# Gated cross-attention and two mixture-of-experts rounds: the first two up products of each round on unscaled transposed rows, with a centred Wv times Wo

**Profile.** The page is one execution under the profiler, slowest core; times in us unless marked ns, Lnnn a source line. Parts: engine busy times, 40 slices in busy tenths (PEclk is TensorE's granted clock), DMA queues, the critical chain, the costliest instruction groups (busy, mean ns, idle before and its releaser), DMA issues.

```text
span 116.9 us, 2316 instructions; the slowest of 8 cores (115.8 to 116.9 us)
## 1 busy us (share of the span) xinstructions
PE 108.9 (93%) x819; PEld 104.9 (90%) x819; DVE 84.3 (72%) x216; ACT 68.5 (59%) x152; POOL 47.5 (41%) x60
## 2 busy tenths in 40 slices
PE   5979899799999999999999999999999999999940
PEld 5958799699988999999999999969999999999930
DVE  0532999856678728969985888763896988588892
ACT  4012547995599778987857646322575754544530
POOL 7542506984099899998314216210000000000220
PEclk9999999999999999999999999999999999999999
DMA  2989999999999300000000000000000000000002
GB/s 52 228 230 284 291 323 290 252 254 296 289 331 330 115 8 0 0 0 6 0 0 0 6 0 0 0 0 0 8 0 0 0 0 6 0 0 3 0 0 90
DMA packets 7077, 10.79 MB, mean 92 GB/s; under 512 B 1029, under 2 KB 2970, under 8 KB 7066
## 3 DMA queue, kind: packets, MB, share of 16 engines
q1 hardware_dynamic: 6922, 10.64, 31.9%
q10 hardware_dynamic: 144, 0.02, 0.1%
HBM read 10.39 MB, written 0.26 MB: 91 GB/s over the span
## 4 chain that ended last, share of the span: by engine, by line
PE 72%; DVE 8%; DMA 7%; ACT 4%; issue 3%; POOL 1%; SPq 1%; POOLq 1%; ACTq 0%; DVEq 0%
PE ps L956 50%; DMA y_raw<-ctxT 7%; PE ps L1036 5%; PE ps L1070 4%; PE ps L976 4%; PE ps L1057 3%; PE ps L1074 2%; PE ps L1017 1%; ACT prob L517 1%; ACT sg L583 1%; PE ps L1213 1%; DVE acc L901 1%; DVE yk L660 1%; DVE ps L813 1%; DVE xT_lo L794 1%
## 5 line engine op out<-in xcount | busy, mean ns | idle before, releaser
L455 POOL TENSOR_TENSOR w_lo<-w_raw,w_hi 128x512 fp32r<-128x512 f32 x22 | 27.8, 1293 | 16.5 <-ACT w_hi L494 16.5
L801 DVE SCALAR_TENSOR_TENSOR h_lo<-ps,colp,h_hi 128x256 fp32r<-128x256 f32 x32 | 14.0, 478 | 8.8 <-ACT h_hi L575 8.7
L583 ACT ACTIVATE sg<-ps,colp 128x256 f32<-128x256 f32 x32 | 13.4, 472 | 7.2 <-PE ps L956 7.0
L575 ACT ACTIVATE h_hi<-ps,colp 128x256 fp32r<-128x256 f32 x32 | 13.5, 474 | 7.0 <-PE ps L956 6.6
L956 PE MATMUL ps<-h_hi,w_hi 128*128 128x256 f32 x64 | 16.9, 287 | 0.1
L956 PE MATMUL ps<-xT_hi,w_hi 128*128 128x256 f32 x64 | 17.0, 287 | 0.0
L956 PE MATMUL ps<-xT_hi,w_lo 128*128 128x256 f32 x64 | 16.7, 283 | 0.0
L956 PE MATMUL ps<-h_hi,w_lo 128*128 128x256 f32 x64 | 16.5, 279 | 0.0
L475 POOL TENSOR_TENSOR a_lo<-aa,a_hi 128x256 fp32r<-128x256 f32 x2 | 1.5, 742 | 33.5 <-ACT a_hi L594 33.4
L956 PE MATMUL ps<-w_hi,a_hi 128*128 128x256 f32 x56 | 14.5, 280 | 0.0
L956 PE MATMUL ps<-w_lo,a_hi 128*128 128x256 f32 x56 | 14.4, 280 | 0.0
(11 more groups left out here) (144 smaller groups left out, 240.3 us busy)
## 6 DMA issues: line engine op xcount, KB each, us to landing
w_raw<-w_ffn SPq DMA_DIRECT2D x22, 256.0 KB, 9.6
y_raw<-ctxT SPq DMA_DIRECT2D x3, 400.0 KB, 9.3
wa<-w_att SPq DMA_DIRECT2D x3, 256.0 KB, 7.0
yn_raw<-ctx SPq DMA_DIRECT2D x1, 672.0 KB, 12.9
yn_raw<-ctx SPq DMA_DIRECT2D x1, 576.0 KB, 12.8
y_raw<-ctxT SPq DMA_DIRECT2D x1, 402.0 KB, 11.0
wa<-w_att SPq DMA_DIRECT2D x1, 320.0 KB, 7.0
x_in<-x SPq DMA_DIRECT2D x1, 256.0 KB, 3.3
```

The lines of the kernel that those rows point to most:

```text
L455: nc.gpsimd.tensor_tensor(w_lo[s][:, mat(m)], w_raw[s][:, mat(m)], f(w_hi[s][:, mat(m)]), ALU.subtract).then_inc(w_split_lo[s], 1)
L575: nc.scalar.activation(h_hi[:, n % 2, c, :], ps[:, H_BANKS[n % 3], c * TOK:c * TOK + TOK], ACT.Identity, bias=colp[:, BU + C * k + c:BU + ...
L583: nc.scalar.activation(sg[:, n % 2, c, :], ps[:, G_BANKS[n % 2], c * TOK:c * TOK + TOK], ACT.Silu, bias=colp[:, BG + C * k + c:BG + C * k ...
L801: nc.vector.scalar_tensor_tensor(out=h_lo[:, n % 2, c, :], in0=ps[:, H_BANKS[n % 3], c * TOK:c * TOK + TOK], scalar=colp[:, BU + C * k + c ...
```

**Old kernel.**

| what | value |
|---|---|
| time, median of 3 runs | 119.09 us (118.79 to 119.43) |
| profiled execution, its own time | 118.71 us |
| its span, slowest core (core 2) | 116.9 us |
| spans of the 8 cores | 115.8 to 116.9 us |
| granted clock of the cores | 0.989 to 1.000 |
| busy TensorE / VectorE / ScalarE / GpSimd | 93% / 72% / 59% / 41% |
| chain that ended last: TensorE / VectorE / DMA / ScalarE | 72% / 8% / 7% / 4% |
| TensorE products recorded at line 956, share of that chain | 50% |

**Computes.**

```python
x = x + tanh(g_xattn) * xattn(layernorm(x), ctx)          # 8 heads are not split: one softmax over 1601 keys
xf = layernorm(x)
for j in range(2):                                         # two rounds
    gate = xf @ router_W[j] + router_b[j]
    ids = top_k(gate + gate_bias[j], 2)
    weights = softmax(where(selected(ids), gate, -inf))
    h = xf @ exp_Wup + exp_bup                             # 6 experts, 256 x 256
    h = silu(h @ exp_Wg + exp_bg) * h
    combined = sum_e weights_e * (h @ exp_Wdown + exp_bdown)
    s = xf @ share_Wup + share_bup                         # 2 shared units
    s = silu(s @ share_Wg + share_bg) * s
    y = xf + combined + sum(s @ share_Wdown + share_bdown)
    xf = y * rsqrt(mean(y * y) + EPS) * norm_w[j]
x = x + tanh(g_ffn) * xf
```

**Modification.** Wv times Wo (with its bias row) gets its row mean taken off, and two more columns that hold the mean; x is centred by its own mean. The attention's sum x2c is then free of a mean, and its mean is kept apart (mean2). Each round transposes raw rows (x2c, or acc of round one), copies and splits them (xr_hi, xr_lo; in round two times the norm's weight), and runs units 0 and 1's up products and the router's gates on them. The reciprocal roots are spread over the partitions by a matmul with the identity, copied to root_rows, and multiply the two up products in PSUM; the router's sums take the root as a scalar. The other units use the normalised rows as before, transposed between the halves of unit 1's up product.

```diff
+def in_sbuf(r, k):
+    return k in (SHARED[0], UNITS - 1) or (r > 0 and k == 0)
 def activations(r, k):
-    if k == UNITS - 1:
+    if k == UNITS - 1 or (r > 0 and k == 0):
         return aa[:]
...
 # GpSimd
-for t in range(TILES): ln_root(1, t)
+for t in range(TILES): norm_root(0, t)
...
 # ScalarE, attention
-nc.scalar.copy(wvo_hi[:], ps[:, VO_BANK, :]...).then_inc(wvo_act, 1)
 sets_high(1, 3)
+act.wait_ge(w_mean, 1)
+for c in range(C):
+    nc.scalar.activation(wvo_hi[:, c, 0:D], ps[:, VO_BANK, c * D:c * D + D], ACT.Identity, bias=wneg[:, c:c + 1])
+nc.scalar.activation(wvo_hi[:, :, D:D + 2], wneg[:].unsqueeze(2).broadcast_to([P, C, 2]), ACT.Identity, scale=-1.0)
...
-sets_high(5, 11)
+sets_high(5, 8)
...
 # ScalarE, rounds
+def root_row(r):
+    act.wait_ge(root_mm, TILES * (r + 1))
+    nc.scalar.copy(root_rows[:], ps[:, ROOT_BANK, 0:TOK]).then_inc(root_act, 1)
-LATER = [14, 15, 17, 18, 19, 20, 21, 22, 22]
+LATER = [12, 14, 16, 18, 19, 20, 21, 22, 22]
 for r in range(ROUNDS):
+    raw_high(r)
+    for t in range(TILES): squares(r, t)
+    if r == 0: sets_high(8, 9)
+    root_row(r)
     for t in range(TILES): input_high(r, t)
-    if r == 0: sets_high(11, 13)
+    if r == 0: sets_high(9, 10)
     after_up(r, 0)                    # unit 0's h_hi; for units 0 and 1 it waits for h_scaled
     if r == 0:
         for t in range(TILES): keep_attended(t)
-        sets_high(13, 14)
+        sets_high(10, 12)
...
 # VectorE, attention
 nc.vector.tensor_tensor(ps[:, VO_BANK, :], ps[:, VO_BANK, :], bo_rows[:], ALU.add).then_inc(wvo_sum, 1)
+nc.vector.tensor_reduce(wmean[:], ps[:, VO_BANK, :]..., AX.X, ALU.add)
+nc.vector.tensor_scalar(wneg[:], wmean[:], -1.0 / D, None, ALU.mult).then_inc(w_mean, 1)
...
 residual(1)
-variance(1)
-normed(0)
-normed(1)
...
 # VectorE, rounds
+def scale_up(r, k):
+    n = UNITS * r + k
+    dve.wait_ge(h_mm, n + 1)
+    if k == 0: dve.wait_ge(root_act, r + 1)
+    both = ps[:, H_BANKS[n % 3], 0:C * TOK].rearrange("p (c n) -> p c n", c=C)
+    nc.vector.tensor_tensor(both, both, root_rows[:].unsqueeze(1).broadcast_to([P, C, TOK]), ALU.mult).then_inc(h_scaled, 1)
 for r in range(ROUNDS):
+    raw_high(r)
+    for c in range(C): raw_low(r, c)
...
+    for t in range(TILES): normed_state(r, t)
+    gate_columns(r)
+    scale_up(r, 0)
     for t in range(TILES): input_low(r, t)
+    scale_up(r, 1)
     h_low(r, 0)
-    selected(r)
+    h_low(r, 1)
+    compared(r)
     for k in range(UNITS):
-        if k < UNITS - 1 and k != 3:
+        if k < UNITS - 1 and k != 3 and not unscaled(k + 1):
             h_low(r, k + 1)
         if k == SHARED[0]:
+            gate_difference(r)
+        activated(r, k)
+        if k == SHARED[0]:
             activated_low(r, 0)
-        activated(r, k)
-        if k == 0:
-            gate_difference(r)
...
 # TensorE
 attention_out(1)
-keep_warm(WARM_NORM + WARM_GAP, SCORE[1][1])
-input_transposes(0, 0)
-keep_warm(WARM_GAP, SCORE[1][1])
-input_transposes(0, 1)
+raw_transposes(0, 0)
+keep_warm(2 * WARM_GAP, SCORE[1][1])
+raw_transposes(0, 1)
...
+def turned_roots(r):
+    if r == 0: pe.wait_ge(mean_done, TILES)
+    for t in range(TILES):
+        pe.wait_ge(ms_pool, TILES * r + t + 1)
+        nc.tensor.matmul(ps[:, ROOT_BANK, t * P:t * P + P], root[:, t:t + 1].broadcast_to([P, P]), ident[:], start=True, stop=True)
+def first_up(r):                       # unit 0's up product, each block as soon as its half of xr is there
...
 # gate(r, k): the bank of the unit two before
-if unit in (SHARED[0], UNITS - 1):
+if in_sbuf(round_, unit):
     pe.wait_ge(g_act, C * (n - 1))
 else:
     pe.wait_ge(a_dve, C * down_index(round_, unit) + C)
...
 for r in range(ROUNDS):
     if r:
-        keep_warm(WARM_NORM, H_BANKS[UNITS * r % 3])
-        for t in range(TILES): input_transposes(r, t)
-    gates_of_high(r, 0)
-    gates_of_low(r, 0)
-    up(r, 0)
-    gates_of_high(r, 1)
-    gates_of_low(r, 1)
+        keep_warm(WARM_GAP, H_BANKS[UNITS * r % 3])
+        for t in range(TILES): raw_transposes(r, t)
+    first_up(r)
+    for t in range(TILES):
+        gates_of_high(r, t)
+        gates_of_low(r, t)
+    turned_roots(r)
+    up(r, 1, [0])
+    for t in range(TILES): input_transposes(r, t)
+    up(r, 1, [1])
+    up(r, 2)
     for k in range(UNITS):
-        if k < UNITS - 1:
+        if UNSCALED <= k < UNITS - 1:
             up(r, k + 1)
         if k == 4: router_weights(r)
         gate(r, k)
         if k >= 3: down(r, late_unit(k))
```

More of the change, by code:

```diff
@@ L79 @@
 BG = BU + C * UNITS
-NCOL = BG + C * UNITS
+BW = BG + C * UNITS
+NCOL = BW + C
 R_RB = 0
@@ L256, in build @@
         wT = sb("wT", [P, TOK], F32R)
+        xr_hi = sb("xr_hi", [P, C, TOK], F32R)
+        xr_lo = sb("xr_lo", [P, C, TOK], F32R)
+        root_rows = sb("root_rows", [P, TOK])
         assert place[0] <= end, (place[0], end)
@@ L324, in attended, with turned, raw, unscaled @@
         def attended(t):
-            return ps[:, OUT_BANK[t], TOK:TOK + D]
-        def turned(t):
-            return ps[:, XS_BANKS[t], 0:D].rearrange("p (c n) -> p c n", c=C)
+            return ps[:, OUT_BANK[t], 0:D + 2]
+        def turned(r, t):
+            return ps[:, XS_BANKS[r][t], 0:D].rearrange("p (c n) -> p c n", c=C)
+        def raw(r, c):
+            return ps[:, XS_BANKS[r][c], 0:TOK]
+        def unscaled(k):
+            return k < UNSCALED
+        def in_sbuf(r, k):
+            return k in (SHARED[0], UNITS - 1) or (r > 0 and k == 0)
         def activations(r, k):
-            if k == UNITS - 1:
-                return aa
+            if k == UNITS - 1 or (r > 0 and k == 0):
+                return aa[:]
             bank = G_BANKS[(UNITS * r + k) % 2]
@@ L409, in _, with ln_root @@
             pool.wait_ge(half_done, 1)
-            def ln_root(n, t):
-                pool.wait_ge(ln_var, TILES * n + t + 1)
-                nc.gpsimd.tensor_tensor(rstd[:, n, t:t + 1], var[:, n, t:t + 1], half[:], ALU.pow).then_inc(ln_rs, 1)
+            def ln_root(t):
+                pool.wait_ge(ln_var, t + 1)
+                nc.gpsimd.tensor_tensor(rstd[:, 0, t:t + 1], var[:, 0, t:t + 1], half[:], ALU.pow).then_inc(ln_rs, 1)
             for t in range(TILES):
-                ln_root(0, t)
+                ln_root(t)
             nc.gpsimd.memset(tri[:], 0.0).then_inc(zeroed, 1)
@@ L459, in _, with norm_root @@
                 set_low(s, m)
+            def norm_root(q, t):
+                pool.wait_ge(sq_act, TILES * q + t + 1)
+                if q:
+                    pool.wait_ge(y_norm, TILES * (q - 1) + t + 1)
+                nc.gpsimd.tensor_tensor(root[:, t:t + 1], sums[:, t:t + 1], half[:], ALU.pow).then_inc(ms_pool, 1)
             for t in range(TILES):
-                ln_root(1, t)
+                norm_root(0, t)
             pool.wait_ge(u_mm, TILES)
@@ L572, in after_up @@
                 wait(act, g_mm, n - 1)
-                act.wait_ge(h_mm, n + 1)
+                if unscaled(k):
+                    act.wait_ge(h_scaled, UNSCALED * r + k + 1)
+                else:
+                    act.wait_ge(h_mm, n + 1)
                 for c in range(C):
@@ L600, in activated_high, with squares, raw_high @@
                     nc.scalar.copy(a_hi[:, m % 3], activations(r, k)).then_inc(a_act, C)
[L602 to L606, removed]
-            LATER = [14, 15, 17, 18, 19, 20, 21, 22, 22]
-            for r in range(ROUNDS):
+            def squares(q, t):
+                act.wait_ge(eps_done, 2 if q else 1)
+                if q:
+                    act.wait_ge(y_dve[t], DOWNS * q)
+                else:
+                    act.wait_ge(o_x2, t + 1)
+                source = acc if q else x2c
+                nc.scalar.activation(sq[:, t, :], source[:, t, :], ACT.Square, scale=1.0 / float(np.sqrt(D)), accum_out=sums[:, t:t + 1]).then_inc(sq_act, 1)
+            def raw_high(r):
+                act.wait_ge(xr_mm, C * r + 1)
+                if r:
+                    nc.scalar.activation(xr_hi[:, 0, :], raw(r, 0), ACT.Identity, scale=colp[:, BW:BW + 1]).then_inc(xr_act, 1)
+                else:
+                    nc.scalar.copy(xr_hi[:, 0, :], raw(r, 0)).then_inc(xr_act, 1)
+            def root_row(r):
+                act.wait_ge(root_mm, TILES * (r + 1))
+                nc.scalar.copy(root_rows[:], ps[:, ROOT_BANK, 0:TOK]).then_inc(root_act, 1)
+            LATER = [12, 14, 16, 18, 19, 20, 21, 22, 22]
+            for r in range(ROUNDS):
+                raw_high(r)
+                for t in range(TILES):
+                    squares(r, t)
+                if r == 0:
+                    sets_high(8, 9)
+                root_row(r)
                 for t in range(TILES):
@@ L636, in _ @@
                         sets_high(LATER[k], LATER[k + 1])
-                for t in range(TILES):
-                    squares(r, t)
+            for t in range(TILES):
+                squares(ROUNDS, t)
         @block.vector
@@ L668, in _ @@
```

(144 more changed lines are left out.)

85 lines of the change are left out of this document (42 added, 43 removed).

**After the run.** The kernel now needs 4.6% more time.

The changed kernel takes 124.39 us (median of 6, 124.07 to 125.70) against 119.09 us before: ratio 1.0455, 95% interval 1.0407 to 1.0504, so 5.3 us slower.

The account below looks back on a forecast made before the run. TensorE was taken to bound the changed stretch. With the 1.8 us earlier start already counted, 2.9 us were booked lost at round one's unit 2 gate product and round two about cancelled: likeliest 121.9 us, range 119.4 to 123.4 us.

Parts of the forecast that it names:

- Slower, since round one's longer way over ScalarE and VectorE makes unit 0's a_lo late, and unit 2's gate product waits for it: Round one: unit 0's a_lo ends near 52.8 us instead of 49.74, delaying unit 2's gate product; slower had chance 0.75.
- If a_lo is in time, only the earlier starts remain, some 0.4 us won a round: Alternative: ScalarE and VectorE keep ahead of unit 2's gate product in round one; time 118.3 us, chance of faster 0.15.
- the router's products, the roots and the transposes: TensorE's stream before the second up half: gates' products, spreading of roots and transposes add about 1.2 us.
- Round two cancels: Round two: no a_lo wait or weight sets; earlier start and added work about cancel against the 87.55 us start.
- 0.4 us for centring Wv times Wo: Ahead of the attention's last sum: centring charged 0.4 us, within a first up product start near 38.7 us.
- transposes and copies: Between the attention's last sum and the first up product: transpose and copy of raw columns charged 0.9 us.
- The sum stops at the late gate product: Loss booked at round one's unit 2 gate product, 2.9 us; round two about cancels, with no clock term.
- The sum: Whole kernel: 2.9 us lost at unit 2's gate product in round one, earlier start already counted; likeliest 121.9 us.

**Why the prediction was right in its direction and wrong in its size.**

The main cause: in round one TensorE comes to unit 2's gate product 4.24 us later than before (54.09 against 49.85 us on the same core), and nothing after it changes the balance. The attention ends about 1.1 us later, the first units' work then takes TensorE longer, and at the end it stands 1.78 us until unit 0's a_lo (the low part of its activations) has been read out of the gate's PSUM bank. The slowest core loses some 1.1 us more, since its TensorE clock halves after that idle stretch.

- *Slower, since round one's longer way over ScalarE and VectorE makes unit 0's a_lo late, and unit 2's gate product waits for it.* The wait came as forecast. Unit 1's h_hi (the rounded high part of its up product) was forecast for 46.4 us and came at 47.26; a_lo was forecast to end at 52.8 us and ended at 53.98, and TensorE, free at 52.31, started at 54.09 us. Counted from the first up product, a_lo's end was forecast 14.1 us on and came 14.5 us on. With a_lo put ahead of the router's second half and unit 1's product the wait of 1.78 us vanished, and 0.79 us stayed won up to round two; with unit 0's product in SBUF it vanished too, and 0.92 us stayed won to the end. The cores that kept their clock had become 4.47 us slower (95.20 to 99.67 us from the attention's first transposes to the end). So the wait is shown, and it is not the whole of the loss.
- *If a_lo is in time, only the earlier starts remain, some 0.4 us won a round.* This step failed. With unit 0's product in SBUF, and so without that wait, unit 2's gate product still started 2.49 us later than before, counted from the transposes (30.59 against 28.10 us). With the centring's small multiply moved to ScalarE as well, the first up product started 1.96 us earlier than before (16.82 against 18.78 us) and unit 2's gate product 1.35 us later (29.45 us). In between, the router's products, the roots and the transposes took TensorE 1.4 us more up to the second half of unit 1's up product (forecast 1.2), and it waited 0.54 us for unit 1's h_hi and 0.36 us for unit 0's product; for these two waits the forecast had no term.
- *Round two cancels.* Right. With round two alone in the new form the kernel took 0.9951 of the time before (0.9896 to 1.0006).
- *0.4 us for centring Wv times Wo.* This term was mis-sized. The attention's second product ended 1.03 us later, because the sum over rows (0.69 us) was followed by a multiply of 128x2 numbers that took 1.20 us on VectorE and ended just after GpSimd's w_lo. With that multiply on ScalarE (0.20 us) the median span of the cores that kept their clock fell from 120.85 to 119.7 us. With 0.2 us more for transposes and copies than forecast, the first up product started at 39.49 us and not at 38.7.
- *The sum stops at the late gate product.* Here a term was missing: what the idle stretch does to the clock. In the trace of the slowest core the granted clock was 1.00 while TensorE stood still, 0.72 in the next 2 us and 0.50 in the 2 us after those, and the next 60 matmuls took 8.86 us instead of 7.34. This hit 22 of 48 cores, and the slowest core each time. In two edited kernels that kept such a wait (1.78 us with the multiply on ScalarE, 2.44 us with two weight sets moved back) it hit 24 of 60 cores; in the three without it, it hit one of 86.
- *The sum.* Forecast 2.9 us late at unit 2's gate product; measured 4.24: about 0.8 from the later first up product, 0.4 from the way from there to a_lo's end, 0.1 from a_lo to the product. The median span of the cores that kept their clock grew by 4.25 us (116.6 to 120.85), the slowest core's in the profiled execution by 5.4 us (116.9 to 122.3), so some 1.1 us are the clock's. The 1.3 us by which the product came later than forecast and these 1.1 us lifted 121.9 to 124.39 us, past the range's end at 123.4; either alone would have stayed inside it.

What stays open: with unit 0's product in SBUF and the multiply on ScalarE together the kernel took 120.89 to 121.97 us, and its cores, from the transposes to the end, 2.4 us more than the kernel before (97.61 against 95.20 us). The traces place this loss: from the first up product to unit 4's gate product TensorE takes 4.48 us longer than before, of which 1.71 us are waits of 0.54, 0.36 and 0.81 us, and the rest is products that now stand in its stream after the first up product, and shorter stalls; 1.96 us had been won ahead of it. No run took these apart. For the wait of 0.81 us, at unit 4's gate product, the traces name a likely part: a cast of 128x24 numbers on VectorE, ahead of the a_lo that this product waits for, took 0.85 us and ended 0.03 us after GpSimd's w_lo; in the kernel with unit 0's a_lo put ahead the cast took 0.40 us, and the wait was 0.37 us. No run moved that cast.

**What to carry to other kernels.**

When a critical stretch is shortened by starting on half-prepared data, walk through the queues of the engines that finish the preparation, up to the first buffer that must come free: what was won at the start can be lost there, and more. Then walk through the stream of the bounding engine itself in the same way: here it was late even with that buffer free. A tiny VectorE instruction is not free beside a busy GpSimd; give it to ScalarE if it stands in front of something that TensorE needs. And where TensorE stands idle for a stretch like the 1.78 us here, on a kernel of eight cores, count more than the stretch: some cores may also lose their clock, and the slowest core sets the time.

**What the runs showed of the hardware that was not expected.**

- A multiply of 128x2 numbers, SBUF to SBUF, took 1.20 us on VectorE and ended 0.03 us after GpSimd's w_lo, on all eight cores; on ScalarE it took 0.20 us beside the same GpSimd work. In the same way a cast of 128x24 numbers on VectorE took 0.85 to 0.89 us in the kernels with unit 0's product in SBUF and 0.18 us on the slowest core of the changed kernel. The Trainium skill, "SBUF — State Buffer", section "Who interferes with whom", says that VectorE and GpSimd share one pair of ports under an exclusive lock, and that a VectorE instruction in a two-port mode, which tensor_scalar and cast can enter, blocks for the whole GpSimd instruction if that one was issued first. The trace agrees, with 1.20 us against 0.20, though it does not show the mode.
- TensorE's granted clock fell to 0.50 (1.2 GHz) on a core whose waits just before were 0.53, 0.35 and 1.78 us, with dense work between and behind them; on the other seven cores of that execution, with waits within 0.02 us of these, it stayed at 1.00 there.
